# Bias tables in 128 copies, dummy products for warm-up, and weight loads that wait for keys and queries

## The diff under test

The biases of keys and queries, and those of the output and the gate, are laid out on the host in 128 copies and loaded as two tables, the first after token pair 0, the second after token pair 1. The zeros, the spread products and the copies out of PSUM go; ScalarE adds 1.0 to the key and the query biases in two instructions of half the width. The warm-up has five dummy products and one more behind the centring of the key weights, and the first key product waits for both halves of the centred weights. The expert, output and value weights and the expert biases are issued only after given steps of keys, queries and key sums, and expert group 2 is issued ahead of the expert biases.

```diff
--- before.py
+++ after.py
@@ -30,9 +30,8 @@
 ROWS = E + 1
 ACCS = 5
 EXPERT_BANKS = 3
-WARM_UP = 4
-B_COLS = 3 * C + E + 1
-B_ROW = 96
+WARM_UP = 5
+BRIDGE = 1
 GATE_OPS = 8
 
 GROUPS = [slice(0, GC + 2 * C)] + [slice(GC + 2 * g * C, GC + 2 * (g + 1) * C) for g in (1, 2, 3)]
@@ -57,7 +56,7 @@
     return slice(i * P, (i + 1) * P)
 
 
-def build(nc, x_cm, x_tm, wk, wq, wv, wo, b_rows, b_value, w_gated, b_exp, out):
+def build(nc, x_cm, x_tm, wk, wq, wv, wo, b_kq, b_gate, b_value, w_gated, b_exp, out):
     ctx = ExitStack()
     with ctx:
         def sb(name, shape, dt=F32):
@@ -85,7 +84,7 @@
         wo_raw = sb("wo_raw", [P, K2, C])
         wo_c = sb("wo_c", [P, K2, CM])
         b_v = sb("b_v", [1, C])
-        b_pad = sb("b_pad", [B_ROW + 1, B_COLS])
+        b_raw = sb("b_raw", [P, 2 * C])
         b_kq1 = sb("b_kq1", [P, 2 * C])
         b_og = sb("b_og", [P, C + E + 1])
         b_o, b_g = b_og[:, 0:C], b_og[:, C:C + E + 1]
@@ -162,7 +161,6 @@
         p_o, p_tq = banks[4], banks[5]
         p_xk, p_kv = banks[6], banks[7]
         p_tn, p_g = banks[6], banks[7]
-        p_bkq, p_bog = banks[6], banks[7]
         p_ksum = banks[6][:, C:2 * C]
         p_sixth = banks[6][:, 0:C]
         mix_banks = (p_o, p_kv)
@@ -179,15 +177,16 @@
             return expert_bank(t, (e - 1) // 2)[:, (e - 1) % 2 * C:((e - 1) % 2 + 1) * C]
 
         ld_w = [sem("ld_wk"), sem("ld_wq")]
-        ld_wv, ld_wo, ld_b, ld_bv, ld_be = (sem(n) for n in ("ld_wv", "ld_wo", "ld_b", "ld_bv", "ld_be"))
+        ld_wv, ld_wo, ld_bkq, ld_bog, ld_bv, ld_be = (
+            sem(n) for n in ("ld_wv", "ld_wo", "ld_bkq", "ld_bog", "ld_bv", "ld_be"))
         ld_e = [sem(f"ld_e{g}") for g in range(len(GROUPS))]
         cm_loaded = [sem(f"cm_loaded{p}") for p in range(PAIRS)]
         tm_loaded = [sem(f"tm_loaded{p}") for p in range(PAIRS)]
         y_stored = sem("y_stored")
-        const_set, ones_set, pad_set = sem("const_set"), sem("ones_set"), sem("pad_set")
+        const_set, ones_set = sem("const_set"), sem("ones_set")
         w_mean_done, w_set_in = sem("w_mean_done"), sem("w_set_in")
         wo_mean, wo_set, bo_mean_set = sem("wo_mean"), sem("wo_set"), sem("bo_mean_set")
-        bias_spread, bias_set = sem("bias_spread"), sem("bias_set")
+        bias_set = sem("bias_set")
         be_hi_set, be_set, we_hi_set = sem("be_hi_set"), sem("be_set"), sem("we_hi_set")
         we_lo_dve, we_lo_gp = sem("we_lo_dve"), sem("we_lo_gp")
         sums1_set, stats1_set, var1_set, rstd1_set = sem("sums1_set"), sem("stats1_set"), sem("var1_set"), sem("rstd1_set")
@@ -241,19 +240,27 @@
             load_projection(0, wk)
             load_image(0)
             load_tokens(0)
+            sp.dma_start(b_raw[:, :], b_kq).then_inc(ld_bkq, 16)
             load_image(1)
             load_tokens(1)
+            sp.dma_start(b_og[:, :], b_gate).then_inc(ld_bog, 16)
             load_image(2)
             load_tokens(2)
             load_image(3)
             load_projection(1, wq)
             load_tokens(3)
+            sp.wait_ge(k_set, 1)
             load_experts(0)
+            sp.wait_ge(k_set, 2)
             sp.dma_start(wo_raw[:, :, :], wo).then_inc(ld_wo, 16)
+            sp.wait_ge(k_set, 3)
             load_experts(1)
+            sp.wait_ge(k_set, PAIRS)
             sp.dma_start(wv_t[:, :, :], wv).then_inc(ld_wv, 16)
+            sp.wait_ge(q_set, 1)
+            load_experts(2)
+            sp.wait_ge(k_sum_set, 1)
             sp.dma_start(be_raw[:, :], b_exp).then_inc(ld_be, 16)
-            load_experts(2)
             load_experts(3)
             for t in range(TILES - 1):
                 sp.wait_ge(y_set, t + 1)
@@ -264,7 +271,6 @@
 
         @block.gpsimd
         def _(gp):
-            gp.memset(b_pad[0:B_ROW, :], 0.0).then_inc(pad_set, 1)
             gp.memset(ident[:, :], 0.0).then_inc(const_set, 1)
             gp.wait_ge(const_set, 1)
             gp.affine_select(out=ident[:, :], in_=ident[:, :], compare_op=ALU.not_equal, fill=1.0, base=0,
@@ -304,7 +310,7 @@
 
             def add_bias(p):
                 if p == 0:
-                    gp.wait_ge(bias_set, 2)
+                    gp.wait_ge(ld_bog, 16)
                 gp.wait_ge(tm_loaded[p], 16)
                 gp.tensor_tensor(x_res[:, pair(p)], x_tok[:, pair(p)], b_o.unsqueeze(1).to_broadcast([P, 2, C]),
                                  ALU.add).then_inc(x_res_set, 1)
@@ -411,16 +417,12 @@
 
         @block.scalar
         def _(act):
-            act.dma_start(b_pad[B_ROW:B_ROW + 1, :], b_rows).then_inc(ld_b, 16)
             act.dma_start(b_v[:, :], b_value).then_inc(ld_bv, 16)
 
-            def projection_biases():
-                act.wait_ge(bias_spread, 1)
-                act.activation(b_kq1[:, :], p_bkq[:, :], ACT.Identity, bias=1.0).then_inc(bias_set, 1)
-
-            def other_biases():
-                act.wait_ge(bias_spread, 2)
-                act.activation(b_og[:, :], p_bog[:, 0:C + E + 1], ACT.Copy).then_inc(bias_set, 1)
+            def biases_in(n):
+                act.wait_ge(ld_bkq, 16)
+                at = slice(n * C, (n + 1) * C)
+                act.activation(b_kq1[:, at], b_raw[:, at], ACT.Identity, bias=1.0).then_inc(bias_set, 1)
 
             def output_weights():
                 act.wait_ge(ld_wo, 16)
@@ -433,7 +435,7 @@
                     act.activation(wo_c[:, k, 0:C], wo_raw[:, k], ACT.Identity, bias=wo_c[:, k, C:C + 1]).then_inc(wo_set, 1)
 
             def output_bias():
-                act.wait_ge(bias_set, 2)
+                act.wait_ge(ld_bog, 16)
                 act.activation(bo_copy[:, :], b_o, ACT.Copy, scale=1.0 / C, accum_out=bo_mean[:, :]).then_inc(bo_mean_set, 1)
 
             def biases_high():
@@ -554,10 +556,10 @@
                 if s == TILES - 1:
                     weights_out(s)
 
-            projection_biases()
-            other_biases()
+            biases_in(0)
             keys_exp(0)
             normalise(0)
+            biases_in(1)
             normalise(1)
             keys_exp(1)
             normalise(2)
@@ -637,6 +639,8 @@
                                          ALU.min, ALU.max).then_inc(k_set, 1)
 
             def queries_in(p):
+                if p == 0:
+                    dve.wait_ge(bias_set, 2)
                 dve.wait_ge(q_projected, 2 * p + 2)
                 for i in range(2):
                     t, at = 2 * p + i, slice(i * C, (i + 1) * C)
@@ -700,7 +704,7 @@
             def gate_logits(t):
                 i = t % 2
                 if t == 0:
-                    dve.wait_ge(bias_set, 2)
+                    dve.wait_ge(ld_bog, 16)
                 dve.wait_ge(gated, t + 1)
                 dve.wait_ge(rstd2_step, 2 * t + 2)
                 dve.scalar_tensor_tensor(logit[:, i], p_g[:, 0:E + 1], rstd2[:, t % 4:t % 4 + 1], b_g,
@@ -863,12 +867,6 @@
                 for _ in range(n):
                     pe.matmul(p_kv[:, 0:P], cen_n[:, :], cen_n[:, :], start=True, stop=True)
 
-            def spread_biases(to, at):
-                pe.wait_ge(ones_set, 2)
-                pe.wait_ge(pad_set, 1)
-                pe.wait_ge(ld_b, 16)
-                pe.matmul(to[:, 0:at.stop - at.start], ones[0:B_ROW + 1, :], b_pad[:, at], start=True, stop=True).then_inc(bias_spread, 1)
-
             def weight_means(n):
                 pe.wait_ge(ld_w[n], 16)
                 product(turn_banks[n][:, 0:C], [(cen_n[:, :], wkq_t[:, n, k]) for k in range(K2)]).then_inc(w_mean_done, 1)
@@ -878,13 +876,10 @@
                 product(to[:, i * C:(i + 1) * C], [(x_in[:, p, k, half(i)], kq_w[n][:, k]) for k in range(K2)]).then_inc(signal, 1)
 
             def project_keys(p):
+                if p == 0:
+                    pe.wait_ge(w_set_in, K2)
                 pe.wait_ge(cm_loaded[p], 16)
-                if p == 0:
-                    for k in range(K2):
-                        pe.wait_ge(w_set_in, k + 1)
-                        first = pe.matmul(k_banks[0][:, 0:C], x_in[:, 0, k, half(0)], kq_w[0][:, k], start=k == 0, stop=k == K2 - 1)
-                    first.then_inc(k_projected, 1)
-                for t in range(2 * p if p else 1, 2 * p + 2):
+                for t in (2 * p, 2 * p + 1):
                     project(t, 0, k_banks[p], k_projected)
 
             def project_queries(p, tiles=2, at=0):
@@ -1057,9 +1052,8 @@
 
             pe.wait_ge(ones_set, 1)
             warm_up(WARM_UP)
-            spread_biases(p_bkq, slice(0, 2 * C))
             weight_means(0)
-            spread_biases(p_bog, slice(2 * C, B_COLS))
+            warm_up(BRIDGE)
             project_keys(0)
             project_keys(1)
             project_keys(2)
@@ -1107,7 +1101,9 @@
     x_tm = x.transpose(0, 2, 1).reshape(CORES, PAIRS, 2, P, C).transpose(0, 1, 3, 2, 4).reshape(CORES, PAIRS, P, 2 * C)
     x_cm, x_tm = _np.ascontiguousarray(x_cm), _np.ascontiguousarray(x_tm)
 
-    rows = _np.concatenate([given(name) for name in ("L0_conv_bk", "L0_conv_bq", "L0_conv_bo", "L0_ffn_b_gate", "L0_ffn_b_thr")])
```

(6 more changed lines are left out.)

## The computation

```python
def kernel_math(x):                      # x (8, 256, 32, 32) f32, one image per core
    n = ln_over_channels(x, 1e-6)
    Q = elu(wq n + bq) + 1 ; K = elu(wk n + bk) + 1 ; V = (wv n + bv) / L      # 8 heads of 32
    KV  = einsum('bhld,bhlv->bhdv', K, V)
    Z   = 1 / (einsum('bhld,bhd->bhl', Q, K.sum over l) + 1e-6)
    x   = x + wo (einsum('bhld,bhdv,bhl->bhlv', Q, KV, Z) * L) + bo
    t   = tokens(x)                      # 1024 tokens of 256 channels for each image
    n2  = ln_over_channels(t, 1e-5)
    w   = softmax(n2 @ W_gate + b_gate) - 0.25 * sigmoid(n2 @ W_thr + b_thr)
    w   = w * (w >= 0) ; w = w / sum(w)
    t   = t + sum over e of w[e] * (n2 @ W_exp[e] + b_exp[e])                   # 8 experts, 256x256
    return image(t)
```

## The kernel as it stood

| what | value |
|---|---|
| time, median of 2 runs | 101.48 us (96.58 to 106.38) |
| the profiled execution's own time | 96.03 us |
| its span on the slowest core | 93.7 us |
| spans of the eight cores | 92.9 to 93.7 us |
| granted TensorE clock, by core | 0.993 to 1.000 |
| busy: TensorE / VectorE / ScalarE / GpSimd | 96% / 72% / 47% / 62% |
| chain of waits: TensorE's share | 93% |
| DMA traffic, slices from 2.3 to 21 us | 177 to 355 GB/s |

### One profiled run, no edit

How to read it: one execution, slowest core, us unless ns; L and a number is a source line. 1 busy time by engine, 2 the same in 40 slices (tenths; PEclk the granted TensorE clock), 3 DMA queues, 4 the chain that set the end, 5 groups by cost and what they waited for, 6 DMA issues and landing times.

```text
span 93.7 us, 1666 instructions; the slowest of 8 cores (92.9 to 93.7 us)
## 1 busy us (share of the span) xinstructions
PE 89.5 (96%) x460; PEld 75.9 (81%) x460; DVE 67.6 (72%) x225; ACT 43.9 (47%) x130; POOL 57.9 (62%) x117
## 2 busy tenths in 40 slices
PE   5999999999999999999999999999999999999960
PEld 5477888888788888888888889889889789788850
DVE  1006798949677699799797968875866776778890
ACT  3121369699572960840745164155183253254310
POOL 6402389988005596593579998779918638538450
PEclk9999999999999999999999999999999999999998
DMA  2989998992000000000000100101000101001002
GB/s 25 296 177 273 301 224 257 297 355 89 0 0 3 0 0 0 0 7 0 0 7 0 56 0 15 41 3 56 7 0 21 35 0 54 2 0 56 0 21 91
DMA packets 4091, 6.49 MB, mean 69 GB/s; under 512 B 402, under 2 KB 1523, under 8 KB 4084
## 3 DMA queue, kind: packets, MB, share of 16 engines
q1 hardware_dynamic: 4080, 6.40, 23.8%
q10 hardware_dynamic: 4, 0.00, 0.1%
HBM read 5.36 MB, written 1.05 MB: 68 GB/s over the span
## 4 chain that ended last, share of the span: by engine, by line
PE 93%; DVE 3%; issue 1%
PE bank L853 71%; PE bank L902 7%; PE bank L870 3%; PE bank L864 2%; PE bank L961 2%; PE bank L944 2%; DVE acc_last L784 1%; PE bank L885 1%; PE bank L917 1%; PE bank L932 1%; PE bank L1015 1%; PE bank L1027 1%; PE bank L924 1%; PE bank L910 1%; DVE bank L784 1%
## 5 line engine op out<-in xcount | busy, mean ns | idle before, releaser
L853 PE MATMUL bank<-we_hi,n_hi 128*128 128x512 f32 (+2 forms) x82 | 24.0, 374 | 0.0
L853 PE MATMUL bank<-we_hi,n_lo 128*128 128x512 f32 (+2 forms) x82 | 21.9, 348 | 0.0
L853 PE MATMUL bank<-we_lo,n_hi 128*128 128x512 f32 (+2 forms) x82 | 21.7, 346 | 0.0
L853 PEld LDWEIGHTS bank<-we_hi,n_lo 128*128 128x128 f32 x82 | 14.2, 189 | 2.1 <-DVE n_lo L697 0.2
L853 PEld LDWEIGHTS bank<-we_lo,n_hi 128*128 128x128 f32 x82 | 14.3, 189 | 2.0
L744 DVE SCALAR_TENSOR_TENSOR acc<-bank,w_scale,acc 128x256 f32<-128x256 f32 x28 | 13.5, 482 | 3.0 <-PE bank L853 2.6
L853 PEld LDWEIGHTS bank<-we_hi,n_hi 128*128 128x128 f32 x82 | 13.6, 190 | 1.6 <-DVE we_lo L608 0.2
L488 ACT ACTIVATE square<-x 128x256 f32<-128x256 f32 x8 | 3.3, 418 | 14.9 <-DVE x L691 14.8
L365 POOL TENSOR_TENSOR triple<-bias_sum,b_term 128x256 f32<-128x256 f32 x7 | 5.1, 733 | 6.7 <-ACT b_term L532 6.7
L853 PE MATMUL bank<-mix,q_turn 128*128 128x258 f32 x32 | 8.3, 381 | 0.0
L853 PE MATMUL bank<-q_w,x_in 128*128 128x256 f32 x32 | 8.0, 383 | 0.0
(11 more groups left out here) (122 smaller groups left out, 182.3 us busy)
## 6 DMA issues: line engine op xcount, KB each, us to landing
we_raw<-in_w_gated SPq DMA_DIRECT2D x3, 512.0 KB, 12.1
x_in<-in_x_cm SPq DMA_DIRECT2D x4, 256.0 KB, 7.0
x_tok<-in_x_tm SPq DMA_DIRECT2D x4, 256.0 KB, 7.2
out_x<-y SPq DMA_DIRECT2D x8, 128.0 KB, 1.8
we_raw<-in_w_gated SPq DMA_DIRECT2D x1, 522.0 KB, 10.3
wkq_t<-in_wk SPq DMA_DIRECT2D x1, 256.0 KB, 4.0
wkq_t<-in_wq SPq DMA_DIRECT2D x1, 256.0 KB, 8.3
wo_raw<-in_wo SPq DMA_DIRECT2D x1, 256.0 KB, 10.5
```

What stands on the lines that cost most here:

```text
L853: m = pe.matmul(to, a, b, start=first and n == 0, stop=last and n == len(terms) - 1)
```

## Timing with the edit

Slower: a run takes 5.8% more time than it did.

| | before | after |
|---|---|---|
| median | 96.52 us (10 runs) | 102.65 us (11 runs) |
| ratio, 95% interval | 1 | 1.0585 [1.0532, 1.0637] |
| span of the slowest core | 93.7 us | 99.6 us |
| spans of all cores | 92.9 to 93.7 us | 96.2 to 99.6 us |
| TensorE busy on the slowest core | 96% | 92% |

The account below looks back on a forecast made before the run. TensorE's queue was taken to bound the kernel: 0.2 (key weights) + 0.5 (bias tables) + 1.7 (wait for the mix) = 2.4 us on 96.3 gives 98.7; predicted 98.8 us, 8 in 10 between 96.8 and 101.8.

Parts of the forecast that it names:

- TensorE's queue sets the end: From first key product to last token tile, TensorE has no long idle stretch; its queue's delays move the end nearly one for one.
- ScalarE's order is the link: In ScalarE's queue, group 3's copy precedes the mix, due at 33.3 instead of 31.6 us; the attention product waits 1.7 us.
- the landing of an expert group: Weight loads: group 1, issued at 18.0 us, lands 2.9 us later, at about 21; ScalarE wants it at 20.0.
- the opening: Kernel start: first key product about 0.2 us later for both weight halves, plus 0.5 us for bias tables between image loads.
- unequal landings: Weight loads landing at different times on the eight cores would add to the 98.7 us sum; no separate size stated.
- ScalarE's stall for group 1: ScalarE waits 1 us at its second copy of group 1; this carries to the key sums, 26.0 before and 27.0 now.
- a later first key product: At the start, the first key product waits for both halves of the centred key weights, about 0.2 us.
- The strongest way to the other side: Held-back loads land in about 2 us, free early image loads, stalls vanish in slack; end 96.3 us; faster given 0.08.

## Looking back

### Why the direction was right and the size too small

The loss is 5.6 us (ratio 1.0585, interval 1.0532 to 1.0637), to about 102.2 us; 98.8 us was forecast, with a range to 101.8, so the measured time lies outside it.

**The main cause** is the six waits that hold back the later weight loads. With them taken away the kernel took 1.34% more than the one before instead of 5.85%; put alone into the kernel before, they made it 6.0% slower. The expert groups then land after ScalarE wants them, ScalarE stands still in front of its copies of them (2.35, 1.78 and 2.71 us on the slowest core), and TensorE waits for what stands behind those copies in the same queue.

**Right: TensorE's queue sets the end, and ScalarE's order is the link.** The forecast named the copy of expert group 1 that ScalarE made at 20.0 us in the kernel before, the first of that group, as what delays the key sums, and its first copy of group 3 as what delays the mix and so the attention product. Both show: TensorE starts the key sums 27.39 - 24.86 = 2.5 us late and the attention product 36.52 - 31.73 = 4.8 us late. On all eight cores the attention product starts 2.4 us behind the start of the first copy of group 3. With that copy moved behind the mix, and the group landing as late as ever, key sums and attention were 6.86 us apart again, as in the kernel before, and the ratio fell to 1.042. For the key sums no run moved the copy of group 1; there the link rests on ScalarE's queue, where the copy that frees the bank of the key sums ends at 27.27 us and the key sums start at 27.39, and on the four waits for key pairs: with these kept and the two later ones gone the kernel took 3.85% more than the one before, 2.5 points more than without any wait.

**Wrong: the landing of an expert group, 2.9 us by the sum.** This is the term that was mis-sized. It came from a 128 KB store that lands in 1.8 us and 384 KB more at 355 GB/s, the best slice of a full queue. Measured, group 2, the only one with nothing ahead of it in the queue, took 3.7 to 4.4 us by core. Group 1 took 4.0 to 6.2 us. The forecast left out that the output weights, 256 KB, are issued 1.26 us ahead of it and land only 2.7 us after their issue; that this is what held group 1 up is likely, but no run shows it alone. Group 3, right behind the expert biases, took 4.0 to 5.3. The error counts twice, as groups 1 and 3 both hold TensorE up: key sums and attention product were put 1.7 us late together, and came 1.58 + 2.26 = 3.8 us late beyond the opening on core 4, and 2.3 to 5.1 us late on the eight cores (from the centring of the query weights to the attention product are 19.8 to 22.6 us; before 17.5, on one core 17.9). The slowest core sets the time, and the forecast, which said that unequal landings would add, put 0.1 us down for it (98.7 to 98.8). One slip went the other way: it passed ScalarE's stall for group 1 on to the key sums in full, and 0.4 to 1.3 us of it never reached them, 0.77 on core 4 (2.35 became 1.58).

The Trainium skill, page "DMA: Bandwidth & Descriptors", section "Anatomy of one DMA — SWDGE (gpsimd) path", has a fit of about 2 us plus the bytes over 436 GB/s, measured on GpSimd's path; an estimate by it is 3.2 us for 512 KB. The trace of this case has 3.7 to 4.4 for a group with nothing ahead of it in SyncE's queue, with all eight cores loading at about the same time, and that decides.

**Left out, but not what made the size: TensorE's clock behind the new waits.** Nothing was put down for it. On the slowest core TensorE idled about 2.3 us ahead of the attention product. Windows of that core (us; busy us and count by engine; granted clock, DMA share, GB/s):

```profile
34.20:36.50 2.30, 0.38 (x2) 0.00 (x0) 1.10 (x3) 2.30 (x6) 1.56 (x2) 1.00 0.00 0
36.50:38.90 2.40, 2.35 (x8) 1.94 (x9) 1.43 (x4) 2.22 (x6) 2.24 (x2) 0.68 0.00 0
38.90:40.90 2.00, 2.00 (x7) 1.60 (x6) 1.20 (x4) 0.38 (x1) 1.23 (x2) 0.53 0.00 0
40.90:44.40 3.50, 3.50 (x19) 3.00 (x18) 3.12 (x11) 0.74 (x5) 1.50 (x2) 1.00 0.00 0
```

The granted clock fell to the lower of its two levels (1.2 GHz; 0.50 in a window from 38 to 40 us): from the attention product to the first gate product took 4.39 us instead of 2.82, 1.57 us lost on this core. The Trainium skill, page "TensorE: Matmul & The Clock Gate", section "What's actually happening", says that the throttled state is the default and that activity releases it; by that rule, a wait can be followed by products at half rate, and the trace agrees: 0.53 behind a wait of 2.3 us, 1.00 again from 40.9 us.

That is not what makes the 5.6 us. Two more cores fell, 0 and 6, at 29 us, behind gaps of 2.63 and 3.73 us ahead of the key sums. There the fall cost next to nothing, because the attention product had to wait for group 3 all the same and still started 2.4 us behind the start of its copy. These two ended at 99.3 and 99.2 us, so without its own fall core 4 (99.6) would have shortened this execution by some 0.3 us, an estimate from these spans. In five of the seven executions that the ratio counts, the slowest core had a mean granted clock of 0.994 to 1.000, as the cores of the kernel before (0.993 to 1.000), where the cores that fell above have 0.979 to 0.983; and these five took 101.4 to 102.8 us.

**Too small: the opening, 0.7 us forecast, 1.3 measured** with the waits taken away. Of the forecast, 0.2 us was for a later first key product; that came at 6.4 to 7.4 us by core, before at 6.2 to 7.4, hardly later, as the key weights themselves landed sooner (2.7 to 3.7 us from their issue, 3.0 to 4.0 before). But the centring of the query weights started at 14.6 to 15.8 us with the waits taken away, against 13.6 to 14.2 before. The traces show two things ahead of it. The images wait behind 0.4 MB of bias tables: TensorE waits up to 1.5 us for one, before up to 0.85. And some cores run their first key products at half rate: five of eight with one dummy product behind the centring of the key weights, two of eight with three, none in the kernel before; that it comes from the work taken off TensorE there is likely but not shown by itself. Both without the waits, three dummy products instead of one left the loss at 1.2%, the tables moved behind images at 1.15%, each inside the other's interval. How the loss is split between the two stays open.

**The strongest way to the other side did not come.** It held that loads issued late would land in about 2 us and free the early images. Group 1 took 4.0 to 6.2, and the images came no sooner: the centring of the query weights started at 14.7 to 15.4 us with the loads held back and at 14.6 to 15.8 without.

In the sum for core 4, 0.95 us from the opening, 1.58 ahead of the key sums, 2.26 ahead of the attention product and 1.57 by the clock are 6.36 us, of which about 0.5 comes back. Core 0 loses as much in another way: 1.14, 2.35 and 2.33 us are 5.8, with nothing lost behind the attention product, and group 1 took 5.6 us to land there instead of 4.4. The time itself rose by 5.6.

### What to carry to other kernels

Loads issued early in one deep queue cost nothing here while they waited; holding one back until a step is done puts its whole landing time in front of whatever the consuming engine has queued behind it. Take that landing time from a load of that size issued the same way and not from the queue's best rate, and add what is still in the queue ahead of it. Before a wait is put on a load, look up the first instruction that reads it and all that stand behind that one in its engine's queue. Price a gap on TensorE by the worst core, not by the mean one; the slow stretch that may follow it counts only where no later wait on that core swallows it.

### What was not expected of the hardware

One load of 512 KB with nothing ahead of it in the queue took 3.7 to 4.4 us by core, and one behind a 256 KB load up to 6.2, while the full queue moved up to 355 GB/s; whether the eight cores' simultaneous loads slow each other was not measured. A gap on TensorE halved its clock on some cores and not on others, and its length alone does not tell which: in the kernel after, gaps of 2.34, 2.63 and 3.73 us were followed by a fall and one of 2.79 was not; in the profiled execution with the copy of group 3 behind the mix, gaps of up to 2.6 us ahead of the key sums were followed by no fall on any core; with only the four early waits kept, one core idled 2.5 us and fell to 0.53 (98.3 us), while the seven others, idle 0.7 to 1.7 us ahead of the same product, kept key sums and attention 6.86 us apart and ended at 94.6 to 96.0 us. In the opening the records show 1.00 for the granted clock even where a product takes twice as long; there only the spacing of the products tells.
